# The x1 stage with transposes ahead of the last sums, and two swaps in the opening

## The chip, the cores and the metric

The kernel runs on the 8 cores of one Trainium2 chip. Each core works on two of the 16 batches and no core talks to another. The metric is the device time in microseconds of the slowest core.

## What is computed

Two layers on a graph with 1024 nodes of width 256 for each batch. For the adjacency that occurs here (0 or 1, symmetric, with its diagonal), the first layer is

```python
e0 = leaky(einsum('bid,bjd->bij', h * a0[:, 0], h))       # slope 0.2
alpha = sigmoid(where(adj == 1, e0, -inf))
x = layernorm(x + einsum('bij,bjd->bid', alpha, h) + bias)
```

and the second one attention with H = 4 heads of F = 64:

```python
Wh = (X @ W).reshape(B, N, H, F)
e = leaky_relu(e_src[:, :, None, :] + e_dst[:, None, :, :], 0.2)
alpha = softmax(where(A > 0, e, NEG_INF), axis=2)
x = layernorm(x + elu(einsum('bijh,bjhf->bihf', alpha, Wh)))
```

Checks on the inputs run beside the work (every adjacency value at most 1, squares of x in range and so on); were one to fail, a general path in the same program would run. It doesn't.

## The kernel before

The program is written by hand for five engines, each with its own queue in order, held together by semaphores. `over_batches` (353) calls for each batch b first `prepare`, then `main`, with `prepare_next` for the batch after and `finish_last` for the one before woven in. A batch has RT = 8 tiles of 128 rows.

**First layer.** TensorE makes the scores of tile t (`score`, 965), ScalarE puts them through two tanh (`squash`, 609), VectorE takes the larger and in batch 0 adds 1 (`leak`, 1253), ScalarE writes the high half in float16 (`high_alpha`, 624), GpSimd the low half (`split_alpha`, 516). Since scores are symmetric, only the part right of the diagonal is made; TensorE turns it (`turn`, 1003), and VectorE multiplies own and turned parts by the edges (`mask_own` 1271, `mask_turned` 1327). `add_up(t)` (1023) is the sum over all nodes, 24 products of 256 columns and one for the bias. VectorE takes it (`free_sum` 1339, `take_sum` 1347: sum and statistics), GpSimd makes 1/sqrt (`scale_rows`, 530), VectorE normalises (`normalise`, 1361). In batch 0 the edges are built from adjacency halves as these arrive: near halves by VectorE in `prepare` (tile 7 by ScalarE, `late_edge`, 642), far halves by `build_far` (1237) and `far_edge` (651). At t = 1 that stands ahead of `leak(1)`, in the loop over s `build_far(s + 1)` stands ahead of `leak(s + 1)` (1402 to 1405).

**x1 stage.** Each tile of x1 is turned by TensorE in float32 (`turn_x1`, 1046, into bank t % 2), ScalarE writes its high half (`x1_part`, 754), VectorE the low one from PSUM (`split_x1`, 1367), TensorE multiplies by W in six products (`value`, 1057), ScalarE takes the result (`take_values`, 764). `turn_x1(t)` waits for `split_x1(t - 2)` for its bank. TensorE's order (1070 to 1092) is: sum 6, in batch 0 the norms of W (`square_norms`, 903), turns 0 and 1, sum 7, turn 2, value 0, turn 3, value 1 and so on. In batch 0 the stage also prepares batch 1: ScalarE casts x's columns (`prepare`, 655), GpSimd subtracts for `cols_lo` (485) behind its last `scale_rows`, VectorE makes `gated_lo` (`gated_low`, 1284). In batch 1 it finishes batch 0's output (`finish`, 1611). SyncE loads batch 1's adjacency tile by tile, each after its check on ScalarE (`check_adj` 696, `check_pair` 707; waits at 431).

**Attention.** 32 steps n = 8 h + t. ScalarE compares by a steep line (`lift`, 815), VectorE masks with the edge (`make_step`, 1459; steps 1, 3 and 6 it makes alone), TensorE multiplies (1137 to 1156). Eight steps may be ahead of TensorE, four lifts ahead of VectorE.

## Time and profile before

| | |
|---|---|
| median of 3 runs | 242.93 us (242.24 to 243.07) |
| profiled execution | 243.71 us |
| its span, slowest core | 241.9 us |
| spans of the cores | 238.4 to 241.9 us |
| busy: PE, DVE, ACT, POOL | 84%, 83%, 76%, 19% |

PE is TensorE, DVE VectorE, ACT ScalarE, POOL GpSimd. A row of a timeline gives the start, the time from first start to last end, the engine, the line of the kernel, the operation, what it writes and reads, the shapes, how many instructions are merged, and in brackets how long the engine was idle ahead of it and who ended that. All rows are of core 1, the slowest, unless another is named.

### The profile page before, as it was taken

How to read it: one execution, taken by the hardware profiler on the slowest of the kernel's cores; microseconds unless marked ns; L12 is line 12 of the kernel's file. 1: busy time of each engine (PE TensorE's matmuls, PEld its weight loads, DVE VectorE, ACT ScalarE, POOL GpSimd, SP SyncE). 2: the span in 40 equal slices, each digit the busy share in tenths (PEclk: the TensorE clock that was granted, in tenths of full speed). 3: DMA queues.
4: the chain of work that ended last, by engine and by line, in shares of the span. 5: the costliest groups of instructions: out<-in, count | busy, mean ns of one | idle time of the engine just before them, and what ended most of it. 6: DMA issues, size and time to landing. Idle time of an engine off the chain costs nothing.

```text
span 241.9 us, 7323 instructions; the slowest of 8 cores (238.4 to 241.9 us)
## 1 busy us (share of the span) xinstructions
PE 203.8 (84%) x3010; PEld 177.8 (73%) x3010; DVE 200.2 (83%) x474; ACT 182.7 (76%) x286; POOL 46.9 (19%) x77
## 2 busy tenths in 40 slices
PE   8597889999698999997999999976999998989200
PEld 8254568798556999997896787765789998989200
DVE  1799998975669998999988789996599999997870
ACT  2578589796357999996798987767589998887070
POOL 2232454542600000000003344654000000000000
PEclk9999999999799999999999999999999999999955
DMA  5999400400986000000200000020200000000014
GB/s 96 310 284 303 144 0 9 168 4 0 265 258 264 3 3 3 3 3 0 91 4 3 0 0 3 0 89 1 87 3 4 3 3 3 3 4 3 3 49 134
DMA packets 7523, 15.77 MB, mean 65 GB/s; under 512 B 795, under 2 KB 3132, under 8 KB 7228
## 3 DMA queue, kind: packets, MB, share of 16 engines
q1 hardware_dynamic: 7068, 14.98, 20.0%
q8 instruction: 25, 0.41, 0.7%
q10 hardware_dynamic: 416, 0.27, 0.3%
q14 instruction: 14, 0.11, 0.2%
HBM read 13.15 MB, written 2.10 MB: 63 GB/s over the span
## 4 chain that ended last, share of the span: by engine, by line
DVE 36%; ACT 15%; PE 12%; DVEq 11%; issue 11%; DMA 6%; SPq 2%; ACTq 2%; POOL 1%; POOLq 1%
DVE weights L1470 7%; DMA adj_cols<-in_adjT_halves 6%; PE ps L1150 4%; ACT alpha L821 4%; PE ps L1066 3%; DVE weights L1465 2%; PE ps L1154 2%; DVE x_rows L1363 2%; DVEq L1568 2%; ACT edge L649 2%; DVE stats L1354 2%; DVE edge_rhs L1497 2%; DVE prod_full L1475 2%; DVE weights L1279 2%; DVEq L1353 2%
## 5 line engine op out<-in xcount | busy, mean ns | idle before, releaser
L1150 PE MATMUL ps<-step_rhs,weights 128*128 128x130 f16 x1024 | 82.5, 219 | 3.6 <-DVE weights L1470 3.5
L1154 PE MATMUL ps<-edge_rhs,edge 128*128 128x65 f16 x768 | 67.2, 193 | 0.0
L1150 PEld LDWEIGHTS ps<-step_rhs,weights 128*128 128x128 f16 x1024 | 63.6, 97 | 4.8 <-DVE weights L1470 2.5
L821 ACT ACTIVATE alpha<-weights,dst_steep 128x1024 bf16<-128x1024 f32 x58 | 62.6, 1137 | 5.8 <-DVE weights L1470 5.2
L1154 PEld LDWEIGHTS ps<-edge_rhs,edge 128*128 128x128 f16 x768 | 58.9, 97 | 0.0
L1039 PE MATMUL ps<-x_parts,weights 128*128 128x256 f16 x384 | 44.5, 272 | 2.7 <-DVE x_rows L1343 1.6
L1039 PEld LDWEIGHTS ps<-x_parts,weights 128*128 128x128 f16 x384 | 36.8, 98 | 7.9 <-issue 1.8
L1470 DVE TENSOR_TENSOR weights<-alpha,edge 128x1024 f16<-128x1024 bf16 x58 | 38.2, 684 | 0.6 <-ACT alpha L821 0.5
L526 POOL TENSOR_TENSOR values<-alpha,values 128x896 f16<-128x896 f32 (+6 forms) x14 | 16.3, 1162 | 89.0 <-ACT alpha L637 74.4
L996 PE MATMUL ps<-cols_hi,gated_hi 128*128 128x512 f16 (+3 forms) x44 | 10.5, 321 | 5.5 <-ACT gated_hi L665 3.0
L1257 DVE TENSOR_TENSOR alpha<-alpha,ps 128x896 f32<-128x896 f32 (+7 forms) x15 | 10.7, 717 | 2.9 <-ACT ps L621 2.7
L1066 PE MATMUL ps<-W_hi,x_parts 128*128 128x264 f16 x64 | 13.0, 294 | 0.0
L1279 DVE TENSOR_TENSOR weights<-values,edge 128x2048 f16<-128x2048 f16 (+7 forms) x16 | 12.3, 771 | 0.2 <-issue 0.2
L756 ACT ACTIVATE x_parts<-ps 128x256 f16<-128x256 f32 x16 | 6.0, 385 | 7.2 <-PE ps L1053 6.9
L1053 PE MATMUL ps<-ident,x_rows 128*128 128x128 f32 x32 | 6.5, 296 | 5.5 <-DVE x_parts L1369 5.4
L996 PE MATMUL ps<-cols_hi,gated_lo 128*128 128x512 f16 (+3 forms) x44 | 10.6, 321 | 0.5 <-DVE gated_lo L1285 0.5
L996 PE MATMUL ps<-cols_lo,gated_hi 128*128 128x512 f16 (+3 forms) x44 | 10.5, 321 | 0.0
L702 ACT ACTIVATE step_rhs<-adj_cols,minus_one 128x1024 f16<-128x1024 int32 x9 | 10.3, 1141 | 0.3
L620 ACT ACTIVATE alpha<-ps 128x896 f32<-128x896 f32 (+7 forms) x15 | 9.1, 608 | 1.8 <-DVE weights L1470 1.8
L534 POOL TENSOR_TENSOR rstd<-var,minus_half 128x1 f32<-128x1 f32 x16 | 9.6, 599 | 2.3
L962 PE MATMUL ps<-ones 128*128 128x128 f32 x56 | 9.1, 329 | 1.1 <-DVE ones L1169 1.1
L996 PEld LDWEIGHTS ps<-cols_hi,gated_hi 128*128 128x128 f16 x44 | 3.9, 98 | 8.3 <-issue 2.2
(199 smaller groups left out, 389.2 us busy)
## 6 DMA issues: line engine op xcount, KB each, us to landing
adj_cols<-in_adjT SPq DMA_DIRECT2D x9, 512.0 KB, 11.8
adj_cols<-in_adjT_halves SPq DMA_DIRECT2D x6, 512.0 KB, 13.7
x_cols<-in_xT_halves SPq DMA_DIRECT2D x4, 512.0 KB, 5.4
x_rows<-in_x_tiles SPq DMA_DIRECT2D x2, 1024.0 KB, 12.5
out<-prod_leak SPq DMA_DIRECT2D x2, 512.0 KB, 2.8
out<-x_rows SPq DMA_DIRECT2D x3, 256.0 KB, 2.2
adj_cols<-in_adjT_halves SPq DMA_DIRECT2D x2, 256.0 KB, 11.5
W_ext<-in_W SPq DMA_DIRECT2D x1, 256.0 KB, 14.6
```

The source lines that it names most:

```text
L526: nc.gpsimd.tensor_tensor(alpha_parts[:, t % 2, 1, 0:width], alpha[:, t % 2, 0:width], alpha_parts[:, t % 2, 0, 0:width], ALU.subtract).th ...
L534: nc.gpsimd.tensor_tensor(rstd[:, t:t + 1], var[:, t:t + 1], minus_half[:, t:t + 1], ALU.pow).then_inc(rstd_ready, 1)
L702: nc.scalar.activation(unused[:, 0:N], adj_cols[:, t, :], ACT.Relu, bias=minus_one[:], accum_out=seen[:, t:t + 1]).then_inc(adj_checked, 1)
L821: nc.scalar.activation(above[:, k % RING, :], src_all[:, h, :], ACT.Relu, bias=dst_steep[:, t, h:h + 1], scale=STEEP).then_inc(above_ready, 1)
L996: last = nc.tensor.matmul(dst, lhs[:, c, own], rhs[:, c, cut], start=(n == 0), stop=(n == len(terms) - 1))
L1039: nc.tensor.matmul(total, weight_parts[:, w, j, t * P:(t + 1) * P], x_parts[:, r, j, :], start=(n == 0), stop=False)
L1066: last = nc.tensor.matmul(ps[:, 4 + t % 2, 0:DX], cols[:, t, c, :], w[:, c, :], start=(n == 0), stop=(n == len(terms) - 1))
L1150: last = nc.tensor.matmul(bank[:, at:at + 2 * F1], step[:, n % STEPS, own], step_rhs[:, part, j, h, :], start=(h >= 1 and i % 3 == 0 and j ...
L1154: last = nc.tensor.matmul(bank[:, at + F1:at + 2 * F1], edge[:, j, own], edge_rhs[:, part, j, h, :], start=False, stop=(j == RT - 1 and pa ...
L1257: last = nc.vector.tensor_tensor(own, own, score_banks(t)[:, 0:width], ALU.max)
L1279: last = nc.vector.tensor_tensor(weight_parts[:, :, t, t * P:N], alpha_parts[:, t % 2, :, 0:width], edge[:, t:t + 1, t * P:N].to_broadcast ...
L1470: nc.vector.tensor_tensor(step[:, n % STEPS, :], above[:, k % RING, :], edge[:, n % RT, :], ALU.min).then_inc(step_ready, 1)
```

## The change

- **Opening, batch 0.** In VectorE's loop `leak(s + 1)` stands ahead of `build_far(s + 1)`. At t = 3 ScalarE does `squash(3)` ahead of `high_alpha(2)`. The near edge of tile 6 goes from VectorE to ScalarE.
- **x1 stage, TensorE.** Norms and turns 0 and 1 come ahead of sum 6, turns 2 and 3 ahead of sum 7; then value(t) and turn(t + 4) in turn.
- **x1 stage, VectorE.** split 0 and 1 come a pass earlier, split 2 and 3 and normalise(6) ahead of `take_sum(7)`, and each later split one place earlier.
- **x1 stage, ScalarE.** The order is new. The cast of x's columns is cut in two halves, the second behind x1_part 1. Tiles 4 and 5 are checked by one instruction in both batches (in batch 0 it stands behind x1_part 3).
- **Checks that leave the stage.** In batch 0 tile 6 is checked at step 21 (tile 7 at 28 as before). In batch 1 tiles 6 and 7 are checked as a pair at step 12, and VectorE's update of `worst` goes from step 9 to 25.
- **GpSimd** waits for all of x1 of the batch before it subtracts for `cols_lo`.

```diff
         def late_edges_of(b):
-            return LATE_EDGES if later(b) else LATE_EDGES[-1:]
+            return LATE_EDGES if later(b) else LATE_EDGES[-2:]
...
                         finish_last(1)
+                        pool.wait_ge(x1_ready, (b + 1) * RT)
                         prepare_next(0)
                         prepare_next(1)
...
-                if part == 0:
-                    for half in range(2):
+                if part == 0 or part == 4:
+                    for half in (1,) if part == 4 else (0,) if later(b) else (0, 1):
...
-                    high_alpha(b, t - 1)
-                    if later(b) and t == 2:
-                        for late in LATE_EDGES:
-                            late_edge(b, late)
-                    squash(b, t)
+                    if b == 0 and t == 3:
+                        squash(b, t)
+                        high_alpha(b, t - 1)
+                    else:
+                        high_alpha(b, t - 1)
+                        if later(b) and t == 2:
+                            for late in LATE_EDGES:
+                                late_edge(b, late)
+                        squash(b, t)
...
-                for t in range(RT + 2):
-                    if t == 2:
-                        for part in range(1, 1 + RT // 2):
-                            finish_last(part)
-                    if t == 2:
-                        check_adj(RT - 2)
-                    if t < RT:
-                        x1_part(t)
-                    if t >= 2:
-                        take_values(t - 2)
-                    if closing(b) and t == 4:
-                        check_adj(RT - 1)
+                if closing(b):
+                    check_pair(RT - 4)
+                prepare_next(0)
+                x1_part(0)
+                x1_part(1)
+                if closing(b):
+                    check_x()
+                prepare_next(4)
+                x1_part(2)
+                x1_part(3)
+                for part in range(1, 1 + RT // 2):
+                    finish_last(part)
+                if not closing(b):
+                    check_pair(RT - 4)
+                for t in range(RT):
+                    take_values(t)
+                    if t + 4 < RT:
+                        x1_part(t + 4)
...
-                    if not closing(b) and n == 28:
-                        check_adj(RT - 1, x1_hi.rearrange('p t c q -> p (t c q)'))
+                    if closing(b) and n == RT + 4:
+                        check_pair(RT - 2, x1_hi.rearrange('p t c q -> p (t c q)'))
+                    if not closing(b) and n in (21, 28):
+                        check_adj(RT - 2 if n == 21 else RT - 1, x1_hi.rearrange('p t c q -> p (t c q)'))
...
+                    if s == RT:
+                        if b == 0:
+                            square_norms()
+                        turn_x1(0)
+                        turn_x1(1)
                     if s == 2 and later(b) or s >= 3:
                         add_up(s - 2)
-                    if b == 0 and s == RT:
-                        square_norms()
-                    if s >= RT:
-                        for t in (2 * (s - RT), 2 * (s - RT) + 1):
-                            turn_x1(t)
-                            if t >= 2:
-                                value(t - 2)
-                for t in range(RT - 4, RT):
-                    turn_x1(t)
-                    value(t - 2)
-                for t in range(RT - 2, RT):
+                    if s == RT:
+                        turn_x1(2)
+                        turn_x1(3)
+                for t in range(RT):
                     value(t)
+                    if t + 4 < RT:
+                        turn_x1(t + 4)
...
+                    if s + 1 < RT:
+                        leak(b, s + 1)
                     if b == 0 and s + 1 <= FAR_BY_VECTOR:
                         build_far(s + 1)
-                    if s + 1 < RT:
-                        leak(b, s + 1)
...
-                    if s == RT + 1:
+                    if s == RT:
                         if b == 0:
                             extend_weights()
                         split_x1(0)
                         split_x1(1)
+                split_x1(2)
+                split_x1(3)
+                normalise(RT - 2)
                 take_sum(RT - 1)
-                normalise(RT - 2)
-                split_x1(2)
+                split_x1(4)
                 normalise(RT - 1)
-                split_x1(3)
-                split_x1(4)
+                split_x1(5)
                 finish_last(("normalise", RT // 2))
-                split_x1(5)
+                split_x1(6)
                 finish_last(("normalise", RT // 2 + 1))
-                split_x1(6)
                 prepare_next(0)
+                split_x1(7)
                 finish_last(("normalise", RT // 2 + 2))
-                split_x1(7)
                 prepare_next(6)
                 finish_last(("normalise", RT // 2 + 3))
...
-                    if n == (RT + 1 if closing(b) else H * RT - 1):
+                    if n == (3 * RT + 1 if closing(b) else H * RT - 1):
```

Inside `check_pair` the waits now cover batch 0 too, and it counts 2.

## Rows read from the trace of the kernel before

**Rows 1.** The cores: span, mean granted clock of TensorE.
```profile
core 1: 241.9 us, clock 0.969
core 3: 240.4 us, clock 0.969
```

**Rows 2.** Windows, cores 1 and 3: engines' busy us, PEclk, DMA share, GB/s.
```profile
63.00:67.00 4.00, 4.00 (x22) 3.13 (x23) 1.60 (x4) 1.76 (x7) 1.42 (x1) 0.57 0.92 244
...
63.00:67.00 4.00, 4.00 (x36) 3.18 (x34) 2.54 (x6) 2.81 (x13) 0.88 (x1) 1.00 0.98 246
```

**Rows 3.** Timeline of VectorE, opening of batch 0: start, us, engine, line, operation.
```profile
25.28 1.18 DVE L1239 TENSOR_SCALAR edge<-adj_cols 128x512 f16<-128x512 int32 x1
26.37 0.94 DVE L1257 TENSOR_TENSOR alpha<-alpha,ps 128x768 f32<-128x768 f32 x1
27.81 0.56 DVE L1262 TENSOR_SCALAR alpha<-alpha 128x768 f32<-128x768 f32 x1 [0.50 <-issue]
```

**Rows 4.** Timelines of ScalarE and TensorE, the same stretch.
```profile
24.80 0.80 ACT L621 ACTIVATE ps<-ps 128x768 f32<-128x768 f32 x1
28.41 0.84 ACT L639 ACTIVATE values<-alpha 128x768 f16<-128x768 f32 x1 [2.80 <-DVE alpha L1262]
...
31.03 0.73 PE L1018 MATMUL ps<-ident_half,values 128*128 128x128 f16 x10 [0.74 <-POOL values L526]
...
36.73 2.78 PE L1039 MATMUL ps<-x_parts,weights 128*128 128x256 f16 x24 [0.82 <-DVE x_rows L1343]
```

**Rows 5.** Timelines of VectorE, GpSimd and TensorE, x1 stage of batch 0.
```profile
57.96 0.42 DVE L1343 SCALAR_TENSOR_TENSOR x_rows<-ps,x_rows 128x256 f32<-128x256 f32 x1 [1.60 <-PE ps L1043]
...
60.23 2.20 DVE L1363 TENSOR_SCALAR x_rows<-x_rows,moments,rstd 128x256 f32<-128x256 f32 x1 [0.44 <-POOL rstd L534]
...
65.87 0.74 DVE L1285 SCALAR_TENSOR_TENSOR gated_lo<-x_cols,gate,gated_hi 128x512 f16<-128x512 f32 x1
...
69.17 0.18 DVE L1445 TENSOR_SCALAR dst_neg<-sd 128x32 f32<-128x32 f32 x1 [0.85 <-ACT sd L769]
...
70.23 0.28 DVE L1375 TENSOR_TENSOR src_rows<-ps,src_rows 32x128 f16<-32x128 f32 x1 [0.43 <-ACT src_rows L761]
...
60.16 4.25 POOL L485 TENSOR_TENSOR cols_lo<-x_cols,cols_hi 128x1024 f16<-128x1024 f32 x2
...
62.91 0.42 PE L1053 MATMUL ps<-ident,x_rows 128*128 128x128 f32 x2 [1.89 <-DVE x_parts L1369]
```

**Rows 6.** Timelines of GpSimd and VectorE: one meeting, and the shape alone.
```profile
126.42 1.89 POOL L526 TENSOR_TENSOR values<-alpha,values 128x896 f16<-128x896 f32 x1 [62.01 <-ACT alpha L637]
...
127.85 1.54 DVE L1279 TENSOR_TENSOR weights<-values,edge 128x2048 f16<-128x2048 f16 x1 [0.16 <-issue]
...
23.14 1.22 DVE L1279 TENSOR_TENSOR weights<-values,edge 128x2048 f16<-128x2048 f16 x1
```

**Rows 7.** Timelines of TensorE and VectorE, x1 stage of batch 1.
```profile
157.49 0.60 PE L1053 MATMUL ps<-ident,x_rows 128*128 128x128 f32 x4
...
162.32 0.41 PE L1053 MATMUL ps<-ident,x_rows 128*128 128x128 f32 x2 [1.50 <-DVE x_parts L1369]
...
159.01 0.38 DVE L1363 TENSOR_SCALAR x_rows<-x_rows,moments,rstd 128x256 f32<-128x256 f32 x1
...
162.42 0.41 DVE L1343 SCALAR_TENSOR_TENSOR x_rows<-ps,x_rows 128x256 f32<-128x256 f32 x1
...
172.01 0.18 DVE L1445 TENSOR_SCALAR dst_neg<-sd 128x32 f32<-128x32 f32 x1 [1.19 <-ACT sd L769]
```

**Rows 8.** Timelines of ScalarE, VectorE and TensorE, attention of batch 1.
```profile
152.27 1.99 ACT L710 ACTIVATE step_rhs<-adj_cols,minus_one 128x2048 f16<-128x2048 int32 x1
...
186.09 7.39 ACT L821 ACTIVATE alpha<-weights,dst_steep 128x1024 bf16<-128x1024 f32 x7
...
195.26 0.69 DVE L1470 TENSOR_TENSOR weights<-alpha,edge 128x1024 f16<-128x1024 bf16 x1
...
200.52 0.29 PE L1150 MATMUL ps<-step_rhs,weights 128*128 128x130 f16 x2 [0.69 <-DVE weights L1470]
```

More of the change, by code:

```diff
@@ L704, in check_adj, with check_pair @@
                     act.drain()
-                def check_pair(t):
-                    act.wait_ge(adj_in[t], b * 16)
-                    act.wait_ge(adj_in[t + 1], b * 16)
+                def check_pair(t, unused=unused):
+                    if b == 0:
+                        act.wait_ge(near_adj_in[group_of(t)], 16)
+                        act.wait_ge(near_adj_in[group_of(t + 1)], 16)
+                        act.wait_ge(far_adj_in[group_of(t)], 16)
+                        act.wait_ge(far_adj_in[group_of(t + 1)], 16)
+                    else:
+                        act.wait_ge(adj_in[t], b * 16)
+                        act.wait_ge(adj_in[t + 1], b * 16)
                     nc.scalar.activation(unused, adj_cols[:, t:t + 2, :].rearrange("p t n -> p (t n)"), ACT.Relu, bias=minus_one[:],
-                                         accum_out=seen[:, t:t + 1]).then_inc(adj_checked, 1)
+                                         accum_out=seen[:, t:t + 1]).then_inc(adj_checked, 2)
                     act.drain()
@@ L718, in main @@
                         copy_x_low(1)
-                    high_alpha(b, t - 1)
-                    if later(b) and t == 2:
-                        for late in LATE_EDGES:
-                            late_edge(b, late)
-                    squash(b, t)
+                    if b == 0 and t == 3:
+                        squash(b, t)
+                        high_alpha(b, t - 1)
+                    else:
+                        high_alpha(b, t - 1)
[3 more added lines that the diff above has]
+                        squash(b, t)
                     if b == 0 and t in (3, 4):
@@ L744, in main @@
                         nc.scalar.activation(W_sq[:, :, 0:D], W_ext[:, :, 0:D], ACT.Square).then_inc(w_squared, 1)
-                prepare_next(0)
-                if closing(b):
-                    check_pair(RT - 4)
-                    check_x()
-                else:
-                    for t in range(RT - 4, RT - 2):
-                        check_adj(t)
                 def x1_part(t):
@@ L1078, in main @@
                         turn(s - 1)
+                    if s == RT:
+                        if b == 0:
+                            square_norms()
+                        turn_x1(0)
+                        turn_x1(1)
                     if s == 2 and later(b) or s >= 3:
                         add_up(s - 2)
-                    if b == 0 and s == RT:
-                        square_norms()
-                    if s >= RT:
-                        for t in (2 * (s - RT), 2 * (s - RT) + 1):
-                            turn_x1(t)
-                            if t >= 2:
-                                value(t - 2)
-                for t in range(RT - 4, RT):
-                    turn_x1(t)
-                    value(t - 2)
-                for t in range(RT - 2, RT):
+                    if s == RT:
+                        turn_x1(2)
+                        turn_x1(3)
+                for t in range(RT):
                     value(t)
+                    if t + 4 < RT:
+                        turn_x1(t + 4)
                 def spread(h):
```

## The prediction

> **What bounds the kernel now.** I read the cores first. The slowest spans 241.9 us and another 240.4 [rows 1]; the windows of 63 to 67 us show why: TensorE's granted clock averages 0.57 on the first and 1.00 on the other [rows 2]. At half clock (1.2 instead of 2.4 GHz) that is 0.86 of a 4 us window, so 1.7 us of work lost. Three of the eight cores show such a stretch. Then I read the timelines of each engine in the stretches that the diff touches, because the share of busy time (PE 84%, DVE 83%) hides who ends last in each.
>
> Opening of batch 0: VectorE builds the far edge of tile 2 while GpSimd subtracts, 1.18 us for an instruction that GpSimd holds up, and only then takes leak(2) [rows 3]. ScalarE waits 2.80 us for that leak, and TensorE has holes of 0.74 and 0.82 us behind it [rows 4]. x1 stage of batch 0: TensorE ends the last sum at 57.9, VectorE takes it, GpSimd gives rstd and at once starts the first of two cols_lo subtractions; the last normalise, 0.38 us alone, lasts 2.20 us beside it. TensorE is idle 1.89 us and its clock falls; dst_neg, VectorE's first work behind the last value product, starts at 69.17 [rows 5]. x1 stage of batch 1: TensorE waits 1.50 us after its last sum, because VectorE carries the output work of batch 0 too [rows 7]. The attention of batch 1 runs against VectorE's steps until TensorE waits for one [rows 8].
>
> **The opening.** squash(2) is done at 25.6 [rows 4], so leak(2) can start at 25.65 instead of 26.37 [rows 3]. Its add is 0.56 us; the 0.50 us gap before it may stay. So it is done at 27.2 to 27.7 instead of 28.37. ScalarE meanwhile does squash(3), which needs only scores of 24.4 and GpSimd's part of tile 1 (26.2), ending at 27.5. high_alpha(2) starts at 27.5 to 27.7 instead of 28.41, and GpSimd's low half follows 0.8 us earlier: TensorE's 0.74 us hole closes. VectorE no longer finds squash(3) late and no longer builds an edge beside GpSimd (1.18 against 0.43 us alone), so leak(3) is done some 1.2 us earlier, and free_sum(0), on which the 0.82 us hole hangs, some 1.1. I take 1.1 us. Bounds: 0 (the gap stays and ScalarE becomes the bound) and 1.56, the two holes together [rows 4]. The near edge of tile 6 moves to ScalarE: some 0.5 us, in front of the copies of x's low part, behind which ScalarE waits for leak(1) anyway. Without that cover it would cost up to 0.5.
>
> **x1 stage, batch 0.** TensorE's queue becomes: norms, turns 0 and 1, sum 6, turns 2 and 3, sum 7, then value(t) and turn(t+4). The same instructions, so only waits count. Two turns of 0.22 us now precede sum 7, which ends at 58.35 (all in the clock of before). ScalarE has half of cols ahead of x1_part(0) and half behind it, 2.2 us each, and both fit between the turns. Eight values of 0.67 us and four turns give 64.6. VectorE: take_sum(7) 58.4 to 59.6, rstd by 60.6, normalise(7) in 0.4 instead of 2.20 us because GpSimd now waits for it. x1 is ready at 61.0 and turn(7) needs it at 61.6: no hole, no low clock. That alone would be 4.3 us.
>
> What is late next: the GpSimd wait moves both subtractions (2.1 us each) to 61.1 and after [rows 5]. VectorE's next work there is gated_lo, which reads two SBUF tensors, 0.74 us [rows 5]. A product of that kind met GpSimd's subtraction once: it started at 127.85, GpSimd ended at 128.3, and it took 1.54 us against 1.22 for the same shape alone [rows 6]. So it waited. Hence gated_lo(0) runs from 63.2, split(7) ends at 64.2 and value(7) at 65.0; GpSimd's second part then runs to 65.95, gated_lo(1) to 66.6, and dst_neg starts at 66.65 instead of 69.17: 2.5 us gained. The 0.43 us that VectorE waited for src_rows [rows 5] is gained too, as TensorE turns sd meanwhile. Together 2.9 us; on a core without the low clock 1.7 less, 1.2. Bounds on the slow core: 1.7 (GpSimd's second part wins and holds gated_lo(0) as well) and 4.3 (no exclusion). The last normalise of before is nearest: it got in between the two parts.
> The Trainium skill says the same of the port (SBUF — State Buffer, "SBUF: two separate sides"): an instruction of VectorE with two SBUF inputs and one of GpSimd that reads SBUF exclude each other for their whole length. By it 2.9 us, without it 4.3; rows 6 agree.
>
> The check of tiles 4 and 5 becomes one instruction; its DMAs wait for the last free_sum anyway. The check of tile 6 moves to step 21, 1.3 us on ScalarE, and its tile's load with it; TensorE is some steps behind there, so I take 0 of 0 to 1.3. The load is then needed only in the first layer of batch 1, which begins behind step 32.
>
> **x1 stage, batch 1.** Sum 6 ends at 157.5 [rows 7]. Turn 2 needs split(0), which VectorE reaches only after take_sum(5) and normalise(4), at 159.3 [rows 7]: split(0) ends at 159.65. So TensorE stands from 157.55 to 159.75, 2.2 us, with sum 7 queued behind the two turns; it ends at 163.1 instead of 160.7. Who waits: VectorE's take_sum(7), at 162.42 before. But VectorE has three instructions of 0.33 us moved ahead of it, so it comes at 163.6 anyway: 1.2 us later. From there x1 is ready 1.2 us later (166.9), shift1 too, and the last two splits hang on it. But only values, no turns, follow turn 7, and the first four are done by then: I get value(7) ending 0.5 us earlier than before and so dst_neg at 171.5 instead of 172.01 [rows 7]. Gain 0.5; bounds -1.2 (all of the delay) and 1.5 (the hole of before, gone). I take the 0.5, summed instruction by instruction; it is nearest to the middle.
>
> **Attention, batch 1.** The checks of tiles 6 and 7 leave the x1 stage, where ScalarE had idle time, and become one pair at step 12: 2.2 us, as the pair at 152.27 (1.99 and its reading) [rows 8]. Lifts are 1.04 us apart (seven in 7.39), so lift(13) comes at 194.6 instead of 192.35 and ends at 195.7; VectorE took it at 195.26. High halves of two products (1.06 us) follow and lift(14) ends at 197.75, where step 14 began at 197.18. That shifts VectorE by 0.65 us, with no idle time up to step 15, for which TensorE already waited 0.69 us at 200.5 [rows 8]. Cost 0.65, bounds 0 and 2.2. VectorE's `worst` update, moved past this, saves nothing.
>
> **Sum.** Slow core: 241.9 - 1.1 - 2.9 - 0.5 + 0.65 = 238.05. The other: 240.4 - 1.1 - 1.2 - 0.5 + 0.65 = 238.25, now the slower. The profiled execution took 243.71 us, 1.8 more than its span: 240.05. The median of the runs is 242.93, 0.8 lower: 239.25. The hole in batch 1 resembles that of batch 0 (1.89 us and 0.23 shortly before), after which three of eight cores fell to half clock. VectorE absorbs some of it; I count 1.1 us at even less than half odds on the slowest core, 0.35. Forecast 239.6 us.
>
> **Rivals.**
> A. GpSimd and VectorE don't exclude each other there, or the tail is hidden: 1.2 us less, 238.4. Rows 6 speak against. Chance 0.12.
> B. The hole in batch 1 drops the clock on a late core and VectorE can't absorb it: 239.25 + 1.7 = 240.95. For: the hole is as long as the one of before. Against: only three of eight fell, and batch 1's 1.50 us hole did nothing. 0.18. The Trainium skill (TensorE: Matmul & The Clock Gate, "Part 1: The HAM clock gate") has the clock follow recent activity, which is this rival; whether it applies depends on where the hole falls.
> C. The opening gives nothing: the gap of 0.50 us stays and ScalarE, nearly without idle time behind it, passes no gain on. 239.6 + 1.1 = 240.7. Chance 0.09.
> D. The other side: TensorE's queue itself. Each us that split(0) comes after sum 6 delays sum 7, in both batches. Batch 1: 2.4 us if TensorE sets the end instead of VectorE's 1.2, and 1.7 of clock, so 2.9 more than summed; batch 0 the same hole and clock, 4.1. 239.25 + 7.0 = 246.2. It decides from 4.5 us of the two together, which gives 243.7. Against: in batch 0 VectorE is idle at sum 6. 0.03.
> E. No change, effects cancel: 0.03.
>
> **Numbers.** The forecast's own case holds 0.55 (238.9 to 240.3). A and its neighbours down to 238.2 and B and C up to 241.1 bring the range to 238.2 to 241.1. A measurement tells about 0.3%, 0.7 us. Faster 0.94, same 0.03, slower 0.03.
>
> **What would show it.** leak(2) some 0.7 us earlier beside ScalarE's squash(3); no long normalise; no PE idle before turn 4 to 7 in batch 0 and clock 1.00 there; gated_lo of 1.8 us or more, twice; a PE hole of about 2.2 us before turn 2 in batch 1; step 15 there waiting 1.3 instead of 0.69 us. Wrong would be: gated_lo at 0.74 us, the clock at half after the hole, or a late first sum in the opening.

## The result, and the profile after

The changed kernel takes 240.14 us (median of 4 runs, 239.97 to 240.79) where the kernel before, on the same chip, takes 242.81 (242.24 to 243.07): a ratio of 0.9888, interval 0.9865 to 0.9911. That is faster by 1.1%, with an interval that leaves out 1, and inside the forecast range, 0.54 us above the forecast. The profiled execution took 240.79 us.

The cores come first again. Columns: span, mean granted clock of TensorE.

```profile
core 0: 236.1 us, clock 0.970
...
core 2: 239.0 us, clock 0.955
```

The slowest core went from 241.9 [rows 1] to 239.0 us. But the fastest is 236.1: the cores of one execution still lie 2.9 us apart. The windows of one stretch in the x1 stage of batch 1 show half of that, in the same columns as [rows 2].

```profile
62.00:66.00 4.00, 2.98 (x23) 1.75 (x22) 3.79 (x9) 1.42 (x5) 1.42 (x1) 1.00 1.02 285
156.00:160.00 4.00, 4.00 (x24) 2.92 (x22) 2.46 (x9) 1.68 (x4) 0.88 (x2) 0.57 0.38 131
...
156.00:160.00 4.00, 3.79 (x35) 3.18 (x33) 3.53 (x13) 2.62 (x10) 1.25 (x4) 1.00 0.38 133
```

On core 2 the low clock of batch 0 is gone (1.00), and a new one of the same depth stands in batch 1 (0.57); core 0 has none. Before, three of eight cores fell in the x1 stage of batch 0 and none in that of batch 1. Now none falls in that of batch 0 and five fall in that of batch 1 (1, 2, 3, 5 and 6).

A stretch between two of VectorE's instructions takes nearly the same time on every core, mostly to 0.02 us and at worst to 0.07, except where the clock differs. This table has the starts in VectorE's timelines of all eight cores, in us. "Opening" runs from the first far edge (L1239, L1249 after) to VectorE's taking of the first sum (sum 0), "x1 stage" of batch 0 from its taking of sum 7 to dst_neg (L1445, L1455), that of batch 1 from the sixth sum (sum 5) to dst_neg, "attention" of batch 1 from dst_neg to the first product for the last head (L1525, L1535).

| stretch | before | after | after - before |
|---|---|---|---|
| opening | 15.09 | 13.89; 14.45 on core 5, at low clock | -1.20 |
| first sum to sum 7, batch 0 | 21.78 | 22.15 | +0.37 |
| x1 stage, batch 0 | 9.54; 11.20 at low clock | 7.83 | -1.71; -3.37 |
| attention of batch 0 to first sum of batch 1 | 68.68 | 68.65 | -0.03 |
| first to sixth sum, batch 1 | 18.99 | 19.00 | 0 |
| x1 stage, batch 1 | 15.16 | 14.22; 15.56 to 15.67 at low clock | -0.94; up to +0.51 |
| attention, batch 1 | 54.30 | 55.50 | +1.20 |

The first two rows belong together with the third: turns 0 to 3 now stand ahead of the last sums, so sum 7 is later and the stage behind it shorter by more. A core that is at full clock throughout gains 1.20 - 0.37 + 1.71 + 0.03 + 0.94 - 1.20 = 2.3 us. One that used to fall in batch 0 and now stays up gains 1.66 more, and one that now falls in batch 1 has up to 1.45 less.

The table begins too late for one part of the change. The near edge of tile 6 that left VectorE stood ahead of the first far edge, so it is in none of these stretches. VectorE's timelines of core 3 before and of core 2 after, from `leak(0)` to the first far edge:

```profile
16.22 1.26 DVE L1251 TENSOR_SCALAR alpha<-alpha 128x512 f32<-128x512 f32 x1
20.54 0.43 DVE L1239 TENSOR_SCALAR edge<-adj_cols 128x512 f16<-128x512 int32 x1
...
16.03 1.26 DVE L1261 TENSOR_SCALAR alpha<-alpha 128x512 f32<-128x512 f32 x1
20.02 0.43 DVE L1249 TENSOR_SCALAR edge<-adj_cols 128x512 f16<-128x512 int32 x1
```

That is 4.32 us before and 3.99 after, 0.33 less. It holds on six of the eight cores after the change; on the other two (4 and 5) VectorE waits for the adjacency to arrive.

**Opening.** Timelines of VectorE, ScalarE and TensorE, answering to [rows 3, 4]:

```profile
24.72 0.95 DVE L1267 TENSOR_TENSOR alpha<-alpha,ps 128x768 f32<-128x768 f32 x1 [0.42 <-ACT ps L622]
25.75 0.56 DVE L1272 TENSOR_SCALAR alpha<-alpha 128x768 f32<-128x768 f32 x1
26.23 0.42 DVE L1249 TENSOR_SCALAR edge<-adj_cols 128x512 f16<-128x512 int32 x1
...
26.56 0.83 ACT L640 ACTIVATE values<-alpha 128x768 f16<-128x768 f32 x1
...
30.26 0.74 ACT L640 ACTIVATE values<-alpha 128x640 f16<-128x640 f32 x1 [1.83 <-DVE alpha L1272]
...
29.21 0.73 PE L1028 MATMUL ps<-ident_half,values 128*128 128x128 f16 x10
...
34.48 1.69 PE L1049 MATMUL ps<-x_parts,weights 128*128 128x256 f16 x14 [0.38 <-DVE x_rows L1353]
```

`leak(2)` no longer follows the far edge but precedes it, and the edge, now built when GpSimd has finished, takes 0.42 instead of 1.18 us. The gap of 0.50 us inside the leak [rows 3] is gone. ScalarE's `high_alpha(2)` no longer waits, for `high_alpha(3)` it waits 1.83 us. TensorE's hole ahead of the turned tiles has closed, and the one ahead of the first sum is 0.38 us where it was 0.82. The moved near edge shows as well: `high_alpha(1)`, which waited 0.6 to 0.8 us for `leak(1)` before, waits for nothing now and starts 0.13 us later behind the first far edge, and `leak(2)` waits 0.42 us for `squash(2)`.

**x1 stage, batch 0.** Timelines of VectorE, GpSimd and TensorE, answering to [rows 5]:

```profile
56.06 0.42 DVE L1353 SCALAR_TENSOR_TENSOR x_rows<-ps,x_rows 128x256 f32<-128x256 f32 x1 [0.49 <-PE ps L1053]
...
58.26 0.41 DVE L1373 TENSOR_SCALAR x_rows<-x_rows,moments,rstd 128x256 f32<-128x256 f32 x1 [0.28 <-POOL rstd L534]
...
59.63 1.80 DVE L1295 SCALAR_TENSOR_TENSOR gated_lo<-x_cols,gate,gated_hi 128x512 f16<-128x512 f32 x1
...
61.69 2.28 DVE L1295 SCALAR_TENSOR_TENSOR gated_lo<-x_cols,gate,gated_hi 128x512 f16<-128x512 f32 x1
63.89 0.17 DVE L1455 TENSOR_SCALAR dst_neg<-sd 128x32 f32<-128x32 f32 x1
...
68.19 0.70 DVE L1495 TENSOR_TENSOR edge_rhs<-values,exp_leak 128x520 f16<-128x520 f32 x1 [0.43 <-issue]
...
58.75 4.67 POOL L485 TENSOR_TENSOR cols_lo<-x_cols,cols_hi 128x1024 f16<-128x1024 f32 x2 [0.53 <-DVE x_rows L1373]
...
64.56 0.33 PE L1125 MATMUL ps<-ident,peaks_wide 128*128 128x128 f32 x1 [0.92 <-DVE peaks_wide L1458]
```

The last normalise takes 0.41 us where it took 2.20, and TensorE never stops between sum 7 and the last value. The price is paid at `gated_lo`: 1.80 and 2.28 us beside GpSimd's two subtractions, where it takes 0.74 alone [rows 5]. At 68.19 stands something new, 0.43 us in which VectorE waits for nothing that the profile shows ("issue").

**x1 stage, batch 1.** Timelines of TensorE and VectorE on core 2, then TensorE's on core 0, answering to [rows 7]:

```profile
154.56 0.74 PE L1063 MATMUL ps<-ident,x_rows 128*128 128x128 f32 x4 [2.22 <-DVE x_parts L1379]
155.13 4.45 PE L1049 MATMUL ps<-x_parts,weights 128*128 128x256 f16 x24
...
167.20 0.18 DVE L1455 TENSOR_SCALAR dst_neg<-sd 128x32 f32<-128x32 f32 x1 [0.53 <-ACT sd L771]
...
153.79 0.74 PE L1063 MATMUL ps<-ident,x_rows 128*128 128x128 f32 x4 [2.22 <-DVE x_parts L1379]
154.37 2.78 PE L1049 MATMUL ps<-x_parts,weights 128*128 128x256 f16 x24
```

TensorE's hole of 2.22 us ahead of turns 2 and 3 is the same on both cores, and so are the 24 products of sum 7 behind it. They take 2.78 us on core 0 and 4.45 on core 2, whose clock fell while they ran.

**Attention, batch 1.** Timelines of ScalarE, TensorE and VectorE, answering to [rows 8]:

```profile
187.53 1.99 ACT L717 ACTIVATE x_parts<-adj_cols,minus_one 128x2048 f16<-128x2048 int32 x1
...
196.39 0.29 PE L1160 MATMUL ps<-step_rhs,weights 128*128 128x130 f16 x2 [1.02 <-DVE weights L1480]
...
209.02 0.45 DVE L1513 TENSOR_SCALAR step_rhs<-edge_rhs 128x1040 f16<-128x1040 f16 x1 [0.45 <-issue]
...
210.58 0.24 DVE L1569 TENSOR_TENSOR worst<-worst,seen 128x17 f32<-128x17 f32 x2
```

The pair of checks takes ScalarE 1.99 us and a read. TensorE's wait ahead of step 15 rises from 0.69 to 1.02 us. Some twelve microseconds later VectorE has another gap of 0.45 us without a releaser, and behind it stands the update of `worst` that used to be at step 9.

### The profile page after: what moved, and what is told of

It reads as the page before. It is cut to its first block, busy times and chain, and to the rows that moved or that the text cites. A ratio compares the mean times of both kernels' runs of the same rounds, so it can differ in the third digit from the quotient of the medians.

```text
span 239.0 us, 7320 instructions; the slowest of 8 cores (236.1 to 239.0 us)
## 1 busy us (share of the span) xinstructions
PE 205.2 (86%) x3010; PEld 178.7 (75%) x3010; DVE 199.1 (83%) x473; ACT 182.0 (76%) x283; POOL 47.3 (20%) x77
## 4 chain that ended last, share of the span: by engine, by line
DVE 31%; ACT 26%; PE 12%; issue 10%; DVEq 8%; ACTq 4%; DMA 3%; POOLq 2%; POOL 2%; SPq 0%
ACT alpha L829 11%; PE ps L1049 5%; DVE weights L1480 5%; DMA x_cols<-in_xT_halves 3%; DVE alpha L1267 2%; DVE gated_lo L1295 2%; DVE weights L1475 2%; DVE edge L1240 2%; ACT edge L650 2%; PE ps L1160 2%; PE ps L1076 1%; ACTq L705 1%; DVE prod_full L1485 1%; DVE weights L1344 1%; ACT ps L622 1%
## 5 line engine op out<-in xcount | busy, mean ns | idle before, releaser
L1049 PE MATMUL ps<-x_parts,weights 128*128 128x256 f16 x384 | 46.2, 279 | 2.0 <-DVE weights L1344 1.1
L1049 PEld LDWEIGHTS ps<-x_parts,weights 128*128 128x128 f16 x384 | 37.6, 100 | 7.6 <-issue 1.4
L1006 PE MATMUL ps<-cols_hi,gated_hi 128*128 128x512 f16 (+3 forms) x44 | 11.0, 333 | 3.3 <-ACT gated_hi L666 2.0
L1076 PE MATMUL ps<-W_hi,x_parts 128*128 128x264 f16 x64 | 11.9, 276 | 0.2 <-DVE x_parts L1379 0.2
L1006 PE MATMUL ps<-cols_hi,gated_lo 128*128 128x512 f16 (+3 forms) x44 | 11.2, 338 | 0.3 <-DVE gated_lo L1295 0.3
L1006 PE MATMUL ps<-cols_lo,gated_hi 128*128 128x512 f16 (+3 forms) x44 | 11.0, 333 | 0.0
L1344 DVE TENSOR_TENSOR weights<-ps,edge 128x1792 f16<-128x1792 f16 (+6 forms) x14 | 9.5, 681 | 0.6 <-PE ps L1028 0.3
L819 ACT ACTIVATE weights<-ps 128x1024 f32<-128x1024 f32 x8 | 8.1, 1009 | 2.6 <-PE ps L1110 2.6
L972 PEld LDWEIGHTS ps<-ones 128*128 128x128 f32 x56 | 8.8, 247 | 1.2 <-DVE ones L1179 1.1
```

What stands on the lines that cost most here:

```text
L972: nc.tensor.matmul(ps[:, bank, 0:P], ones[:], ones[:], start=True, stop=True)
L1006: last = nc.tensor.matmul(dst, lhs[:, c, own], rhs[:, c, cut], start=(n == 0), stop=(n == len(terms) - 1))
L1049: nc.tensor.matmul(total, weight_parts[:, w, j, t * P:(t + 1) * P], x_parts[:, r, j, :], start=(n == 0), stop=False)
L1076: last = nc.tensor.matmul(ps[:, 4 + t % 2, 0:DX], cols[:, t, c, :], w[:, c, :], start=(n == 0), stop=(n == len(terms) - 1))
L1344: nc.vector.tensor_tensor(weight_parts[:, :, rows, own], turned_parts(t)[:, :, 0:(RT - 1 - t) * P].rearrange("p k (j q) -> p k j q", q=P), ...
```

## The experiments

The line diffs are against the changed kernel. "Stretch" means those of the table above; a stretch tells more here than the time of a run, because the first far edge begins at 18.5 to 21.4 us, as the data arrive, over the cores and executions.

**The changed kernel once more**, on the chip of two of the later runs.

> The changed kernel itself, timed beside e8_all on the same chip: ratio to before 0.989 again; by stretches as in its first profile: opening 13.9 us, x1 stage of batch 0 7.8, of batch 1 14.2 or, on cores that fall to half clock, 15.7, attention of batch 1 55.5.

240.27 us (10 runs), ratio 0.991 (0.988 to 0.9939). Every stretch repeats to 0.05 us on the cores at full clock. Three cores fell in batch 1, one in the opening.

**The checks of tiles 6 and 7, and `worst`, back where they were.**

```diff
                 if closing(b):
                     check_x()
+                    check_pair(RT - 2)
                 prepare_next(4)
...
-                    if closing(b) and n == RT + 4:
-                        check_pair(RT - 2, ...)
...
-                    if n == (3 * RT + 1 if closing(b) else H * RT - 1):
+                    if n == (RT + 1 if closing(b) else H * RT - 1):
```

> The changed kernel with the pair of checks of tiles 6 and 7 of batch 1 taken from step 12 of the attention back into the x1 stage, behind check_x, where ScalarE waits 3.0 us for turn 2, and the worst update back at step 9. Theory: step 15 and all behind it come 0.7 us earlier, and the last take_head 1.2 us earlier in relation to dst_neg (54.3 us from dst_neg of batch 1 to the last take instead of 55.5), the x1 stage stays as long: about 239.0 us, ratio to before 0.984. Rival: VectorE and not ScalarE is late at step 13 to 15, then 55.5 us stay and the time is 240.1, ratio 0.989.

Attention of batch 1 takes 54.29 to 54.34 us on the eight cores, the 54.30 of before, and the x1 stage of batch 1 keeps its 14.22 or 15.67. The pair costs nothing in the stage. 239.83 us, ratio 0.989 (0.982 to 0.996). As a time that is what the rival had; but an interval 3.4 us wide can't tell 1.2 us, and the stretch can. TensorE's wait is that of before, and VectorE has no gap at step 24. Timelines of this kernel:

```profile
195.93 0.29 PE L1159 MATMUL ps<-step_rhs,weights 128*128 128x130 f16 x2 [0.69 <-DVE weights L1479]
...
208.21 0.44 DVE L1512 TENSOR_SCALAR step_rhs<-edge_rhs 128x1040 f16<-128x1040 f16 x1
```

**Only `worst` left late.** The pair goes back into the x1 stage as above, the update stays at step 25.

> The pair of checks of tiles 6 and 7 back in the x1 stage of batch 1 as in e1_pair, but the worst update left at step 25. It splits the 1.2 us that e1_pair won in the attention. Theory: the pair at step 12 costs 0.7 (step 15 late), the update at step 25 costs 0.2 (VectorE sets the end there) and a gap of 0.45 us that nothing in the profile releases stands where it stands in the order of instructions: from dst_neg to the last take 54.5 us, or 54.9 if the gap stays at step 24. Rival: the pair costs all of it, then 54.3 us.

54.80 us on all eight cores. So the late update costs 0.50 us, and the pair at step 12 the other 0.70 (55.50 - 54.80). Of the 0.50, 0.45 are the gap, which is here without the pair, too; the two small instructions take 0.15 wherever they stand. VectorE's timeline:

```profile
207.78 0.44 DVE L1512 TENSOR_SCALAR step_rhs<-edge_rhs 128x1040 f16<-128x1040 f16 x1 [0.45 <-issue]
...
209.34 0.24 DVE L1568 TENSOR_TENSOR worst<-worst,seen 128x17 f32<-128x17 f32 x2
```

It stands before the update, at the same instruction of step 24 as in the changed kernel. With the update back at step 9 the same instruction follows its forerunner at once (208.21, above). How an update that comes later brings a gap ahead of itself, the trace doesn't show.

**Turns 2 and 3 behind sum 7 in batch 1.** Batch 0 keeps the new order.

```diff
-                    if s == RT:
+                    if s == (RT + 1 if closing(b) else RT):
                         turn_x1(2)
                         turn_x1(3)
```

> The changed kernel with turns 2 and 3 of batch 1 behind the last sum again, batch 0 as changed. Theory: TensorE's hole of 2.2 us ahead of the last sum goes, no core falls to half clock in this stage, and dst_neg comes at the same distance from the first sum of batch 1 as on the cores of the changed kernel that kept the full clock (33.2 us), since VectorE sets that end; the slowest core gains up to 1.4 us: 238.9 us, ratio 0.984. Rival: the hole sets the end (TensorE, not VectorE), then the distance falls by up to 2.2 us on every core and the ratio is 0.978. Second rival: the holes only move behind the last sum and the clock falls all the same: 240.1, ratio 0.989.

No core falls in batch 1: the stage takes 14.22 us on all eight. That is the time of a full-clock core of the change, so at full clock the order of turns 2 and 3 is worth nothing in batch 1, neither gain nor loss. 239.42 us, ratio 0.9871 (0.9797 to 0.9946). The spans are 235.6 to 237.5 us, those of the change 236.1 to 239.0. The other three executions have no trace; in two of them one core has a mean clock of 0.962, so that this order never falls isn't shown by it alone. TensorE's timeline:

```profile
154.47 0.60 PE L1063 MATMUL ps<-ident,x_rows 128*128 128x128 f32 x4
...
157.23 0.41 PE L1063 MATMUL ps<-ident,x_rows 128*128 128x128 f32 x2 [1.49 <-DVE x_parts L1379]
```

A hole is still there, 1.49 us, but behind sum 7 and the first value, and it is shorter, as in [rows 7].

**The hole filled.** The turns stay where the change has them; 14 products of ones, which nothing reads, stand ahead of turn 2 in batch 1.

```diff
                     if s == RT:
+                        if closing(b):
+                            keep_busy(3, 14)
                         turn_x1(2)
                         turn_x1(3)
```

> The changed kernel with 14 products of 128 columns, of ones, in batch 1 ahead of turn 2, where TensorE waits 2.2 us for split 0 (some 1.8 us of work that nothing uses). Theory: the clock falls because TensorE stands there, so with the hole filled no core falls and all have 14.2 us in that stage. Rival: the clock falls for another reason at that time (the load of the chip), then some cores have 15.7 us still.

TensorE's timeline and window, in the columns used before:

```profile
151.47 3.29 PE L972 MATMUL ps<-ones 128*128 128x128 f32 x28
...
155.04 2.78 PE L1049 MATMUL ps<-x_parts,weights 128*128 128x256 f16 x24
...
156.00:160.00 4.00, 4.00 (x38) 3.59 (x37) 3.45 (x13) 2.82 (x10) 0.94 (x3) 1.00 0.36 130
```

No core falls. The stage takes 14.60 us on all eight, 0.38 more than 14.22, because the filling makes turn 2 late: the 14 float32 products stand as 28 in the trace and take 3.29 us, where 1.8 was expected. One run: 239.24 us, where the change took 240.27 on this chip. Order unchanged and clock kept: it is the idle time ahead of turn 2 that drops the clock, not the turns ahead of the sum.

**GpSimd without its wait.**

```diff
                     if t == 7:
                         finish_last(1)
-                        pool.wait_ge(x1_ready, (b + 1) * RT)
                         prepare_next(0)
```

> The changed kernel without GpSimd's wait for x1. Theory: GpSimd starts its subtraction 0.5 us earlier, right behind rstd 7, normalise(7) is held to 2.2 us again, turn 7 comes some 1.0 us after TensorE wants it and TensorE has a hole of about 1.1 us; but the two gated_lo lie behind GpSimd's parts for the most part and take about 0.75 to 1.2 us. From the last sum taken to dst_neg: 8.0 us, about as in the changed kernel (7.8). Ratio 0.989, so the wait by itself brings nothing. Rival: the wait is what the stage gained by, without it the distance is 9.0 us or more, ratio 0.994.

Timeline of VectorE:

```profile
58.52 2.20 DVE L1372 TENSOR_SCALAR x_rows<-x_rows,moments,rstd 128x256 f32<-128x256 f32 x1 [0.28 <-POOL rstd L534]
...
61.31 1.95 DVE L1294 SCALAR_TENSOR_TENSOR gated_lo<-x_cols,gate,gated_hi 128x512 f16<-128x512 f32 x1
...
63.51 0.73 DVE L1294 SCALAR_TENSOR_TENSOR gated_lo<-x_cols,gate,gated_hi 128x512 f16<-128x512 f32 x1
...
65.80 0.28 DVE L1384 TENSOR_TENSOR src_rows<-ps,src_rows 32x128 f16<-32x128 f32 x1 [0.43 <-ACT src_rows L762]
```

The long normalise is back, 2.20 us. But TensorE has turns and values to do by now, and dst_neg comes only 0.60 us later (stretch 8.43 instead of 7.83). The wait for `src_rows` is back too, 0.43 us, and the attention of batch 0 takes 69.05 instead of 68.65. In all the wait is worth 1.0 us: 0.60 in the stretch, between the theory's 0.2 and the rival's 1.2, and 0.40 behind it. 241.21 us (10 runs), ratio 0.9933 (0.9904 to 0.9963).

**`gated_lo` ahead of GpSimd's subtractions.** VectorE makes both behind split 0 and 1, while GpSimd has only small work for `scale_rows`.

```diff
                         split_x1(0)
                         split_x1(1)
+                        prepare_next(0)
+                        prepare_next(6)
                 split_x1(2)
...
-                prepare_next(0)
                 split_x1(7)
                 finish_last(("normalise", RT // 2 + 2))
-                prepare_next(6)
```

> The changed kernel with both gated_lo of the first half of batch 1 made right behind split 1, while VectorE waits 1.6 us for sum 6 and GpSimd is still idle. Theory of the port: both take 0.75 us instead of 1.80 and 2.28, GpSimd's two parts take 4.25 instead of 4.67, dst_neg comes 1.0 us earlier in relation to the last sum taken (6.8 instead of 7.8 us), ratio 0.985. Rival: the long gated_lo are a slowness of their own (their operands, SBUF traffic of the loads that run then): they stay long or something else in that stretch gets longer, dst_neg comes no earlier, 0.989.

Timelines of VectorE and GpSimd:

```profile
50.07 1.40 DVE L1295 SCALAR_TENSOR_TENSOR gated_lo<-x_cols,gate,gated_hi 128x512 f16<-128x512 f32 x2
...
61.51 0.34 DVE L1455 TENSOR_SCALAR dst_neg<-sd 128x32 f32<-128x32 f32 x1 [2.06 <-ACT sd L771]
...
62.57 0.28 DVE L1385 TENSOR_TENSOR src_rows<-ps,src_rows 32x128 f16<-32x128 f32 x1 [0.27 <-ACT src_rows L763]
...
57.60 4.21 POOL L485 TENSOR_TENSOR cols_lo<-x_cols,cols_hi 128x1024 f16<-128x1024 f32 x2 [0.53 <-DVE x_rows L1373]
```

The two products take 1.40 us together, early (50.07), GpSimd's pair 4.21 instead of 4.67, and the stretch falls from 7.83 to 6.60 us. Of those 1.23 us, 0.41 are lost again: VectorE now waits 0.27 us for `src_rows`, and the attention stretch takes 69.06 instead of 68.65. Net 0.8 us. 240.03 us, ratio 0.9886 (0.9816 to 0.9957): as a time that is the rival's number, but the interval is 3.4 us wide and can't tell 0.8. The stretch can: the products are short where GpSimd has only small work, and nothing in the stretch got longer for it, against the rival.

**The opening: both swaps undone** (the near edge of tile 6 stays on ScalarE).

```diff
-                    if s + 1 < RT:
-                        leak(b, s + 1)
                     if b == 0 and s + 1 <= FAR_BY_VECTOR:
                         build_far(s + 1)
+                    if s + 1 < RT:
+                        leak(b, s + 1)
...
-                    if b == 0 and t == 3:
+                    if b == 0 and t == RT:
                         squash(b, t)
                         high_alpha(b, t - 1)
```

> The changed kernel with both swaps of the opening undone: far edge ahead of leak in VectorE's loop, high_alpha(2) ahead of squash(3) on ScalarE (the near edge of tile 6 stays with ScalarE). Theory: from the first far edge to the first sum taken 15.1 us again instead of 13.9, all later stretches as in the changed kernel. Rival: the near edge that moved had a part in it, then 14.6 us or less.

The opening takes 14.81 us (14.71 and 14.75 on two cores whose first far edge waited for its data), not the 15.09 of before that was expected: 0.28 of the 1.20 don't come from the swaps. The stretch behind it takes 22.22 instead of 22.15, so to sum 7 the swaps are worth 0.99. One run, 241.78 us.

**VectorE's swap alone undone** (the first part of that diff).

> The changed kernel with VectorE's swap alone undone. Theory: both swaps are needed for the full gain: the far edge beside GpSimd is long again (1.18 us) and leak(2) late by 1.1, so high_alpha(2), with GpSimd's low half of tile 2 and turn 2 behind it, comes at the old time: 14.9 us from the first far edge to the first sum taken. Rival: ScalarE's swap carries the gain, then 14.2 us or less.

14.81 us again, and 22.22 to sum 7. Timelines of VectorE and ScalarE:

```profile
24.56 1.32 DVE L1249 TENSOR_SCALAR edge<-adj_cols 128x512 f16<-128x512 int32 x1
...
26.82 0.56 DVE L1272 TENSOR_SCALAR alpha<-alpha 128x768 f32<-128x768 f32 x1
...
27.41 0.84 ACT L640 ACTIVATE values<-alpha 128x768 f16<-128x768 f32 x1 [0.42 <-DVE alpha L1272]
...
31.60 0.74 ACT L640 ACTIVATE values<-alpha 128x640 f16<-128x640 f32 x1 [2.31 <-DVE alpha L1272]
```

The far edge stands beside GpSimd again and takes 1.32 us. But the add of the leak follows at once: the gap of 0.50 us [rows 3] isn't there, although the order is that of before. That is the 0.28 (0.50 less the 0.14 by which the edge is longer, to within 0.1). The gap belongs to neither swap. The edge is longer because GpSimd's part of tile 1, beside which it stands, starts 0.15 us later behind the first far edge, and that follows `high_alpha(1)`, which the moved near edge holds up. With both swaps undone this near edge is the opening's one difference from before; whether it, or one of the changes elsewhere in the program, took the gap away isn't shown. One run, 241.68 us.

**ScalarE's swap alone undone** (the second part).

> The changed kernel with ScalarE's swap alone undone. Theory: leak(2) is early, high_alpha(2) follows at once, squash(3) follows that and is still done before leak(3) wants it, so most of the gain stays: 14.1 us. Rival: squash(3) then ends behind GpSimd's low half and leak(3) waits for it: 14.6 us or more.

13.89 us: the whole gain is there without it. ScalarE's timeline:

```profile
25.81 0.84 ACT L640 ACTIVATE values<-alpha 128x768 f16<-128x768 f32 x1 [1.66 <-DVE alpha L1272]
...
29.72 0.74 ACT L640 ACTIVATE values<-alpha 128x640 f16<-128x640 f32 x1 [0.82 <-DVE alpha L1272]
```

ScalarE waits 1.66 us for `leak(2)`, and then 0.82 for `leak(3)`; in the changed kernel it was 0.66 for GpSimd and 1.83 for `leak(3)`. VectorE is what TensorE waits for, and its row is the same. One run, 241.48 us; two of the cores (2 and 3) were at half clock near 21 to 26 us, which made their openings 14.72 and 14.34.

**The three edits together**: pair and `worst` as before, turns 2 and 3 behind sum 7 in batch 1, `gated_lo` early.

> e1_pair, e2_turns and e3_gated together. Theory: the stretches add, since each part keeps to its own: 0.8 us from the early gated_lo, 1.4 on cores that fell to half clock, 1.2 in the attention of batch 1. Slowest core: 2.4 us or more below the changed kernel, 237.4 us, ratio 0.977 to before. Rival: in batch 1 the stretches share a bound (VectorE's output work), or the moved instructions bring a gap of 0.45 us elsewhere; then 238.2 or more, 0.981.

236.98 us (5 runs, 236.78 to 237.15), ratio 0.9771 (0.9724 to 0.9817), where the changed kernel took 240.27 on the same chip. The stretches add up: x1 stage of batch 0 6.60, attention of batch 0 69.06, x1 stage of batch 1 14.22 and attention 54.31, to 0.04 us on every core: 1.23 - 0.41 + 1.19 = 2.0 us less than a full-clock core of the change, and 1.45 more on one that fell. Spans are 233.4 to 235.0 us. In its five executions no core's mean clock is under 0.969, where the lowest core of each of the changed kernel's ten has 0.954 to 0.968. This version beats both kernels.

## Why the prediction was right, and where it wasn't

The forecast was 239.6 us and the result 240.14. The mechanisms were mostly right, but that the sum comes so near is in part luck. On the side of the change it was short by about 1.0 us (opening 0.10, x1 stage of batch 0 0.14, that of batch 1 0.44 at full clock, the near edge 0.33 that had no term); against it, by about 1.65 (half clock in batch 1, 1.45 instead of 0.35, and attention 0.55). The difference, 0.6, is about the 0.54 us by which it missed.

**Opening, -1.1: measured -1.20, by half the reasoning.** `leak(2)` ahead of the far edge carries 0.92 (14.81 - 13.89) and does what was said, down to the edge of 0.42 us. The squash(3) part of the argument brought nothing; it was credited with the hole's closing together with the other. The last 0.28 come from a gap that the prediction let stay, and that went with neither swap. The moved near edge of tile 6 was to be hidden on ScalarE and had no term of its own. Most of it is hidden, but not all (0.13 us of `high_alpha(1)`), because VectorE, without that edge, no longer leaves ScalarE waiting for `leak(1)`. What the step left out is the other side: 0.33 us less on VectorE ahead of the first far edge.

**x1 stage of batch 0, -2.9 on a slow core, -1.2 on another.** Measured in dst_neg: 21.79 + 11.20 - 22.15 - 7.83 = 3.0 and, without the low clock, 21.78 + 9.54 - 22.15 - 7.83 = 1.34. The exclusion of GpSimd and VectorE was the step on which most hung. `gated_lo` shows it twice (1.80 and 2.28 against 0.74), taking the instructions out of the way gives 1.23 us, and rival A (no exclusion) is out. The order that was predicted came: value(7) ends (62.67), then GpSimd's second part (63.42), then `gated_lo(1)`, then dst_neg. The prediction had dst_neg 2.5 us earlier, and it was 3.0. The further 0.43 us of the `src_rows` wait did go, as predicted, but the unreleased gap of 0.43 at 68.19 took its place, and the attention stretch stayed at 68.65. The Trainium skill (SBUF — State Buffer, "SBUF: two separate sides") has a VectorE instruction with two SBUF inputs and a GpSimd one that reads SBUF exclude each other for the whole of an instruction. The trace agrees for `gated_lo`, 1.80 and 2.28 us against 0.74. It also shows the normalise, with one such tensor, held to 2.20 us against 0.41, and that a waiting VectorE instruction gets in between two GpSimd instructions issued back to back: in the kernel without the wait the normalise ends at 60.72 us (58.52 + 2.20), while GpSimd's pair runs from 58.45 to 62.71.

**The check of tile 6 at step 21, 0: right.** The stretch from dst_neg to batch 1's first sum is 68.65 against 68.68.

**x1 stage of batch 1, -0.5: -0.94 at full clock, +0.51 at half.** TensorE's hole is 2.22 us where 2.2 was worked out. At full clock VectorE absorbs it. The difference of 0.44 is most likely one gap of 0.42 us without a releaser that VectorE had in this stage before and has no more; this was read from the traces, not tested. VectorE's timeline of the kernel before, core 1:

```profile
164.42 0.18 DVE L1357 BATCH_NORM_AGGREGATE moments<-stats 128x2 f32<-128x6 f32 x1 [0.42 <-issue]
```

The half clock is rival B's mechanism. Its place and cause were right (the hole filled: no core falls, 0 of 8; turns moved back: 0 of 16 over the traces of two kernels). What was wrong was its chance. "I count 1.1 us at even less than half odds on the slowest core" looked at one core, but the time is that of the slowest of eight. In the nine profiles that have this order of turns, 43 of 72 cores fell in batch 1, at least three in each, and in all nine the slowest core was one of them. The Trainium skill (TensorE: Matmul & The Clock Gate, "Part 1: The HAM clock gate") has the clock follow recent activity; the trace agrees, with 43 of 72 cores falling behind the hole and 0 of 8 where it is filled. The price is 1.2 to 1.5 us on a core that falls (1.45 on the slowest of the changed kernel), not 1.7 and not 0.35.

**Attention of batch 1, +0.65: +1.20.** The pair, on which the 0.65 was worked out, costs 0.70. The step that failed is the sentence "VectorE's `worst` update, moved past this, saves nothing": moving it costs 0.50, of which some 0.45 is a gap that appears at an instruction two steps of the loop away. VectorE has no idle time to take it up, so all of it goes to the end. The mark set for this step, TensorE's wait ahead of step 15, was 1.3 us and is 1.02.

**Sum.** On the changed kernel's slowest core against core 3 of before, at full clock there [rows 1], the terms are -1.20 + 0.37 - 1.71 - 0.06 + 0.51 + 1.20 = -0.9. The spans differ by 1.4. Of the other 0.5, 0.33 are the near edge that left VectorE ahead of the first far edge, and 0.2 that `leak(0)` began at 16.03 instead of 16.22 us, ahead of anything that the change moves. Rival C (the opening gives nothing) and D (TensorE's queue sets the end) didn't happen; D's delay of sum 7 was there in batch 1, and VectorE, not TensorE, set the end at full clock.

## What to carry to other kernels

When GpSimd and VectorE both work from SBUF near the end of a stage, place the VectorE product where GpSimd has only tiny work, and don't only make one wait for the other: the wait was worth 1.0 us, the other place 0.8 on top of it (the other place without the wait wasn't tried). A hole on TensorE is to be priced over all cores that run, since the slowest counts: what three in eight suffer, nearly every run suffers. And with the engine that sets the end nearly full, an instruction moved "for free" has its own price; undo one edit at a time and compare stretches between fixed instructions, which mostly repeated to 0.07 us or better where run times of this kernel spread over 1 to 2 us. Begin the first of them ahead of everything that the edit moves: the table above began behind a near edge, and missed 0.33 us.

## What the runs showed that wasn't expected

**Gaps without a releaser.** In each of these kernels VectorE has one or two idle times of 0.42 to 0.50 us for which the profile shows no wait. They stand at the same instruction on all eight cores and in repeated profiles, and move, come or go when the code around is edited: inside leak(2) and in the x1 stage of batch 1 before; at 68.19 and 209.02 in the changed kernel; with `worst` back, none at the second place. Their coming and going seems to account for 0.28, 0.42 and 0.45 us of three stretches, as much as some steps of the prediction; only the last was tested. The same instruction has the gap in one version and not in another, so it isn't its own work that makes it. What causes them wasn't tried and stays open.

**The clock.** A hole of 2.22 us dropped TensorE to 1.2 GHz (granted clock 0.57 over the stretch of 156 to 160 us) on 43 of 72 cores, at the same place in nine profiles; a hole of 1.49 us one sum later did so on none of 16. Which cores fall changes from execution to execution.

TensorE also falls in the opening at times: 7 of the 104 cores over all thirteen profiles were at half clock near 21 to 26 us, at a cost of 0.4 to 0.8 us. The rows that go with it are these of the changed kernel, core 5, from VectorE and TensorE (granted clock 0.56 from 22 to 24 us):

```profile
20.11 0.43 DVE L1249 TENSOR_SCALAR edge<-adj_cols 128x512 f16<-128x512 int32 x1 [1.51 <-DMA adj_cols<-in_adjT_halves]
...
21.59 0.60 PE L1006 MATMUL ps<-cols_hi,gated_hi 128*128 128x512 f16 x2 [2.60 <-DVE alpha L1267]
```

All seven are among the ten cores on which VectorE waited 0.63 us or more for the DMA ahead of its first far edge; TensorE's hole behind that was 1.72 to 2.60 us there. On the other 94 cores the hole was 1.69 us or less and none fell. So these falls go with late data and the hole that it makes, and not with the swaps. None of the three profiles that have the far edge ahead of `leak` had such a wait (0.47 us at most). Whether the change makes it likelier, since VectorE now reaches that edge 0.33 us earlier, isn't shown.
